# Rows bank, float32 relative scores in row groups, and values for two heads at a time

## The edit

In the distance attention the sums of squares (`rows`) go to the two alternating projection banks, and the second gate projection goes to the bank of the values; ScalarE takes the rows before it inverts the sums of weights, and VectorE clamps once more before it takes the rows. In the relative attention the bf16 parts and their way through DRAM are gone. Queries, keys and positions stay float32 in SBUF in two copies, the second with its halves swapped; keys and positions stand there four times, each time masked to every fourth head, and a product is a float32 matmul on 32 rows, in one of four row groups. The content product now comes five steps after the position product. Values are applied, folded and divided once for two heads, with 9 columns in each of four column groups, and the exponentials have four buffers in place of two.

```diff
-SHARED_BANKS = {("rows",): "sums", ("values", 0): "values", ("values", 1): "sums"}
+SHARED_BANKS = {("gate", 1): "values", ("values", 0): "values", ("values", 1): "sums"}
...
-        name = SHARED_BANKS.get(use[:1] if use[0] == "rows" else (use[0], use[-1]))
+        name = SHARED_BANKS.get((use[0], use[-1]))
...
         bank = bank_of(use)
+        if part == 3 and pr == 1 and u:
+            e.wait_ge(d.gated, 2 * u)
...
     def square_rows(u):
         bank = bank_of(("rows", u))
-        if u >= 3:
-            e.wait_ge(d.sums_logged, u - 2)
         e.wait_ge(d.squared_in, 4 * (u + 1))
...
             e.wait_ge(d.prj_read, PRJ["values", u, 1] + 1)
+            e.wait_ge(d.prj_read, PRJ["gate", u, 1] + 1)
...
             keep_gate(u - 1, 0)
             keep_gate(u - 1, 1)
+        if now:
+            clamp(u, 1)
         if after:
             rows_rest(u + 1)
-        if now:
-            clamp(u, 1)
         if u + 2 < UNITS and (u + 2) % NG == 0:
             keep_x((u + 2) // NG)
+        if before:
+            gate(u - 1, 0)
         if after:
             rows_parts(u + 1)
-        if before:
-            gate(u - 1, 0)
         if now:
             clamp(u, 2)
...
+        if after:
+            rows_high(u + 1)
         if 2 <= u < UNITS + 2:
             invert(u - 2)
-        if after:
-            rows_high(u + 1)
         if b >= 0:
...
-LEAD = 4
+LEAD = 5
 NU, NK = 2, 4
 NE = 8
-SPLITS = ((0, 0, 0, 1, 1, 2), (0, 0, 0, 1, 1, 2), (0, 1, 2, 0, 1, 0))
+
+
...
+def head_of(w):
+    b, at = divmod(w, H1)
+    return b, NR * (at % NR) + at // NR
+
+
+def rows_of(w, copy):
+    g = (w % NR + 2 * copy) % NR
+    return slice(RQ * g, RQ * g + RQ), (w % H1) // NR
+
+
+def pair_at(step):
+
+    w = step - LEAD - 2
+    return w // 2 if 0 <= w < WORK and w % 2 else None
+
+
+def heads_of(pair):
+    b, h = head_of(2 * pair)
+    return b, h, slice(h, h + NR + 1, NR)
...
-    c.PART, c.RES = sb("c_PART", [P, 3, 3, T], BF16), sb("c_RES", [P, 3, T])
-    c.QU, c.QV = sb("c_QU", [P, 2, HB, T], BF16), sb("c_QV", [P, 2, HB, T], BF16)
-    c.KR, c.PR = sb("c_KR", [P, 2, HB // 2, T], BF16), sb("c_PR", [P, H1 // 2, T], BF16)
-    c.V, c.fold = sb("c_V", [P, 2, NT, H1, 32]), sb("c_fold", [P, DH + 1])
-    c.fraw, c.fWT, c.fbb = sb("f_raw", [P, 2, D]), sb("f_WT", [P, 2 * D + NE]), sb("f_bb", [P, 2 * D])
...
+    c.Wq, c.Wk = sb("c_Wq", [P, 2, D]), sb("c_Wk", [P, 2, D])
+    c.Wv, c.Wo = sb("c_Wv", [P, D]), sb("c_Wo", [P, D])
+    c.cols = sb("c_cols", [P, 8])
+    c.mask, c.mask16 = sb("c_mask", [P, NR]), sb("c_mask16", [P, H1])
+    c.bv, c.bo = sb("c_bv", [P, D]), sb("c_bo", [P, D])
+    c.QU, c.QV = sb("c_QU", [P, 2, 2, T]), sb("c_QV", [P, 2, 2, T])
+    c.KM, c.PM = sb("c_KM", [P, 2, 2, NR, T]), sb("c_PM", [P, 2, NR, T])
+    c.V, c.fold = sb("c_V", [P, 2, NT, H1, DV]), sb("c_fold", [P, 2 * DV])
...
-    c.MX, c.EX, c.OT, c.RS = sb("c_MX", [P, 2, NT]), sb("c_EX", [P, 2, NT, T]), sb("c_OT", [P, T]), sb("c_RS", [P, NT])
+    c.MX, c.EX, c.OT, c.RS = sb("c_MX", [P, 2, NT]), sb("c_EX", [P, 4, NT, T]), sb("c_OT", [P, T]), sb("c_RS", [P, NT, 2])
...
-def stack_parts(e, k, c, n):
-    to = k.stack_dram[n].rearrange("(h j e) t -> j h e t", j=6, e=DH)
-    for j, part in enumerate(SPLITS[n]):
-        e.dma_start(to[j], c.PART[:, n, part, :]).then_inc(c.parts_moved, 16)
...
+        own = c.fold[:, DV * (q // 2):DV * (q // 2) + DV]
+        e.affine_select(out=own, in_=own, compare_op=ALU.not_equal, fill=1.0, base=-32 * q, pattern=[[-1, DV]],
+                        channel_multiplier=1).then_inc(c.blank, 1)
...
+    e.tensor_copy(c.cols[:, :], c.j_ps[:, 0:8]).then_inc(c.j_read, 1)
+    e.tensor_reduce(c.mask16[:, :], k.ident.rearrange("p (m e) -> p m e", e=DH), AX_X, ALU.add).then_inc(c.mask_made, 1)
+    e.wait_ge(c.mask_made, 1)
+    e.tensor_reduce(c.mask[:, :], c.mask16.rearrange("p (g r) -> p r g", r=NR), AX_X, ALU.add).then_inc(c.mask_made, 1)
...
+    for copy in range(2):
+        e.wait_ge(c.j_made, J["p", copy] + 1)
+        for r in range(NR):
+            t = e.tensor_scalar(c.PM[:, copy, r, :], c.j_ps, c.mask[:, r:r + 1], None, ALU.mult)
+        t.then_inc(c.j_read, 1)
...
-def split_high(e, c, n, col):
-
-    e.activation(as_tiles(c.PART[:, n, 0, :]), split_view(c, n), ACT.Identity, bias=c.cols[:, col:col + 1]
-                 ).then_inc(c.hi_made[n], 1)
...
-def split_left(e, c, n, col, turn, use):
-    e.wait_ge(c.j_made, J[use] + 1)
-    e.wait_ge(c.hi_made[n], turn + 1)
-    if turn:
-        e.wait_ge(c.low_made[n], turn)
-    return e.scalar_tensor_tensor(as_tiles(c.RES[:, n, :]), split_view(c, n), c.cols[:, col:col + 1],
-                                  as_tiles(c.PART[:, n, 0, :]), ALU.add, ALU.subtract)
-
...
-def split_low(e, c, n, turn):
-    e.wait_ge(c.mid_made[n], turn + 1)
-    e.tensor_tensor(c.PART[:, n, 2, :], c.RES[:, n, :], c.PART[:, n, 1, :], ALU.subtract).then_inc(c.low_made[n], 1)
...
-    def load_stacks(cl):
-        b, half = divmod(cl, 2)
-        i = cl % 2
-        e.wait_ge(c.parts_moved, 128 + 288 * (b + 1))
-        if cl >= 2:
-            e.wait_ge(c.u_made, 4 * HB * (cl - 1))
-            e.wait_ge(c.s_made, 4 * HB * (cl - 1))
-        for odd in range(2):
-            rs = slice(64 * odd, 64 * odd + STACK)
-            for dst, n in ((c.QV[rs, i, odd:HB:2, :], 1), (c.QU[rs, i, odd:HB:2, :], 0), (c.KR[rs, i, :, :], 2)):
-                v = k.stack_dram[n].rearrange("(q o r) t -> o r q t", o=2, r=STACK)[odd]
-                e.dma_start(dst, v[:, half * (HB // 2):(half + 1) * (HB // 2), :]).then_inc(c.stacked[i], 16)
 
...
     def positions(w, n):
-        h, cl, g, use = w % H1, w // HB, w % HB, 4 * w + n
-        if g == 0 and n == 0:
-            e.wait_ge(c.stacked[cl % 2], 96 * (cl // 2 + 1))
-            if cl == 0:
-                e.wait_ge(c.parts_moved, 128)
+        b, copy, use = w // H1, n % 2, 4 * w + n
+        rows, r = rows_of(w, copy)
+        if w % H1 == 0 and n == 0:
+            e.wait_ge(c.j_read, J["q1", b] + 1)
         if use >= 2:
             e.wait_ge(c.u_kept, use - 1)
-        e.matmul(c.u_ps[n % 2], c.QV[:, cl % 2, g, n * P:(n + 1) * P], c.PR[:, h // 2, :], start=True, stop=True
-                 ).then_inc(c.u_made, 1)
+        e.matmul(c.u_ps[n % 2], c.QV[rows, b % 2, copy, n * P:(n + 1) * P], c.PM[rows, copy, r, :],
+                 start=True, stop=True).then_inc(c.u_made, 1)
 
     def scores(w, n):
-        cl, g, use = w // HB, w % HB, 4 * w + n
+        b, copy, use = w // H1, n % 2, 4 * w + n
+        rows, r = rows_of(w, copy)
+        if w % H1 == 0 and n == 0:
+            e.wait_ge(c.j_read, J["k1", b] + 1)
         if use >= 2:
             e.wait_ge(c.mixed, use - 1)
-        e.matmul(c.c_ps[n % 2], c.QU[:, cl % 2, g, n * P:(n + 1) * P], c.KR[:, cl % 2, g // 2, :],
+        e.matmul(c.c_ps[n % 2], c.QU[rows, b % 2, copy, n * P:(n + 1) * P], c.KM[rows, b % 2, copy, r, :],
                  start=True, stop=True).then_inc(c.s_made, 1)
...
-    def apply(w):
-        b, h = divmod(w, H1)
-        e.wait_ge(c.exps_made, 2 * w + 2)
-        if h == 0:
+    def apply(pair):
+        b, h, _ = heads_of(pair)
+        e.wait_ge(c.exps_made, 4 * pair + 4)
+        if pair % (H1 // 2) == 0:
             e.wait_ge(c.j_read, J["v", b] + 1)
-        if w:
-            e.wait_ge(c.ot_made, w)
-        for jb in range(NT):
-            t = e.matmul(c.o_ps[32 * jb:32 * jb + 32, :], c.V[:, b % 2, jb, h, :], c.EX[:, w % 2, jb, :],
-                         start=True, stop=True)
+        if pair:
+            e.wait_ge(c.ot_made, pair)
+        else:
+            e.wait_ge(c.o_blank, 1)
+        for first in (0, 2):
+            for second in range(2):
+                for odd in range(2):
+                    jb, at = first + odd, 32 * (2 * second + odd)
+                    t = e.matmul(c.o_ps[at:at + DV, :], c.V[:, b % 2, jb, h + NR * second, :],
+                                 c.EX[:, (2 * pair + second) % 4, jb, :], start=first == 0, stop=first == 2)
         t.then_inc(c.pv_made, 1)
 
-    def fold(w):
-        e.wait_ge(c.ot_made, w + 1)
-        side(("fold", w))
+    def fold(pair):
+        e.wait_ge(c.ot_made, pair + 1)
+        side(("fold", pair))
         for n in range(NT):
             t = e.matmul(c.n_view[:, n, :], c.OT[:, n * P:(n + 1) * P], c.fold[:, :], start=True, stop=True)
...
-        if half == 0 and w >= 2:
-            e.wait_ge(c.pv_made, w - 1)
-        e.activation(c.EX[:, w % 2, 2 * half:2 * half + 2, :], c.t_ps[:, :, :], ACT.Exp, scale=SCALE, bias=zero
+        if half == 0 and w >= 4 and w % 2 == 0:
+            e.wait_ge(c.pv_made, w // 2 - 1)
+        e.activation(c.EX[:, w % 4, 2 * half:2 * half + 2, :], c.t_ps[:, :, :], ACT.Exp, scale=SCALE, bias=zero
...
-        if name == "q":
-            e.wait_ge(c.hi_made[1], b + 1)
-            split_left(e, c, 0, 0, b, p)
-            split_left(e, c, 1, 1, b, p).then_inc(c.j_read, 1)
-        if name == "k":
```

(124 more changed lines are left out.)

83 lines of the change are left out of this document (15 added, 68 removed).

## The program it belongs to

```python
def _L0_attn_ref(X, W_in, b_in, W_out, b_out):      # 16 heads, 64 channels each for Q, K, V, G
    ...
    Q, K, V, G = jnp.split(P, splits, axis=-1)
    W = jnp.power(EPS + _cdist(Q, K), -P_POW)
    W = W / (EPS + jnp.sum(W, axis=-1, keepdims=True))
    A = jnp.einsum('hbts,hbse->hbte', W, V)
    H = G * A
    ...
def _L1_attn_ref(x, ln_g, ln_b, Wq, bq, Wk, bk, Wv, bv, Wp, Wo, bo, u_bias, v_bias):
    ...
    q = (xn @ Wq + bq).reshape(B, S, H, dh)
    k = (xn @ Wk + bk).reshape(B, S, H, dh)
    v = (xn @ Wv + bv).reshape(B, S, H, dh)
    p = (pe @ Wp).reshape(S, H, dh)
    content = jnp.einsum('bihd,bjhd->bhij', q + u_bias, k)
    pos = jnp.einsum('bihd,jhd->bhij', q + v_bias, p)
    pos = _relative_shift(pos)
    attn = jax.nn.softmax((content + pos) * scale, axis=-1)
    head = jnp.einsum('bhij,bjhd->bihd', attn, v).reshape(B, S, Dm)
    return head @ Wo + bo
```

## The kernel as it stood

| stretch, us | what runs | PE | DVE | ACT | POOL | clock | DMA |
|---|---|---|---|---|---|---|---|
| 520 to 780 | distance attention | 229.14 | 153.34 | 181.22 | 187.14 | 0.92 | 0.09 |
| 1420 to 1680 | relative attention, first heads | 162.22 | 141.64 | 118.50 | 53.81 | 0.77 | 0.82 |
| 1680 to 1940 | relative attention | 208.68 | 199.18 | 156.12 | 53.35 | 0.91 | 0.95 |
| 1940 to 2200 | relative attention | 206.54 | 197.27 | 154.49 | 51.77 | 0.91 | 0.94 |

### One profiled run, no edit

The page is one execution under the profiler, slowest core; times in us unless marked ns, Lnnn a source line. Parts: engine busy times, 40 slices in busy tenths (PEclk is TensorE's granted clock), DMA queues, the critical chain, the costliest instruction groups (busy, mean ns, idle before and its releaser), DMA issues. The chain is left out here.

```text
span 2582.6 us, 31882 instructions
## 1 busy us (share of the span) xinstructions
PE 1965.5 (76%) x10891; PEld 989.4 (38%) x10891; DVE 1632.4 (63%) x3614; ACT 1440.6 (56%) x1707; POOL 1167.9 (45%) x705
## 2 busy tenths in 40 slices
PE   6889898989899898951076257878887877878885
PEld 2234232323233242320055124544545454535453
DVE  4556655556656665628932245868686877777775
ACT  4766666767766666620043145656565656556662
POOL 1777777777777777752088211212121212111220
PEclk9899898989999898975588668989898898989997
DMA  4201001010101010112087399998999898989991
GB/s 96 76 18 31 19 19 30 18 30 14 27 19 31 18 27 18 26 34 49 0 174 140 68 290 326 300 328 274 321 289 319 286 317 298 302 276 313 283 307 45
DMA packets 217227, 377.93 MB, mean 146 GB/s; under 512 B 55622, under 2 KB 153708, under 8 KB 200684
## 3 DMA queue, kind: packets, MB, share of 16 engines
q1 hardware_dynamic: 171756, 235.11, 32.6%
q10 hardware_dynamic: 36864, 134.50, 14.5%
q0 software_dynamic: 8448, 6.30, 1.8%
HBM read 187.60 MB, written 169.87 MB: 138 GB/s over the span
## 5 line engine op out<-in xcount | busy, mean ns | idle before, releaser
L640 POOL TENSOR_TENSOR a_S<-a_S 128x1024 f32<-128x1024 f32 x256 | 476.9, 1894 | 322.1 <-ACT a_S L575 322.1
L1317 POOL TENSOR_SCALAR x<-x,c_MX 128x512 f32<-128x512 f32 x128 | 200.1, 1563 | 882.0 <-DVE c_MX L1667 882.0
L420 DVE TENSOR_SCALAR a_S<-ps 128x1024 f32<-128x1024 f32 x256 | 301.6, 1220 | 213.1 <-PE ps L295 213.1
L1667 DVE CUSTOM_DVE_ANT_0 x<-ps,c_SK 128x512 f32<-128x512 f32 x512 | 333.2, 686 | 141.8 <-DMA c_SK<-shift_dram 69.4
L1507 ACT ACTIVATE c_EX<-ps,eps_cols 128x1024 f32<-128x1024 f32 x256 | 284.6, 1112 | 239.7 <-PE ps L1409 189.1
L1494 ACT ACTIVATE c_U<-ps 128x512 f32<-128x512 f32 x512 | 279.4, 595 | 182.3 <-PE ps L1390 135.8
L1409 PE MATMUL ps<-ident,x 128*128 128x128 f32 x2048 | 293.9, 291 | 80.7 <-issue 39.3
L570 ACT ACTIVATE a_S<-a_S,eps_cols 128x2048 f32<-128x2048 f32 x128 | 249.3, 1995 | 128.0 <-DVE a_S L420 128.0
L1409 PEld LDWEIGHTS ps<-ident,x 128*128 128x128 f32 x2048 | 255.8, 151 | 149.0 <-issue 94.5
L645 POOL TENSOR_TENSOR a_W<-a_S 128x1024 f32<-128x1024 f32 x128 | 312.5, 2472 | 0.0
L295 PE MATMUL ps<-a_QP,a_KP 64*128 64x512 f32 x1024 | 288.6, 687 | 0.0
(11 more groups left out here) (236 smaller groups left out, 2608.4 us busy)
## 6 DMA issues: line engine op xcount, KB each, us to landing
shift_dram<-c_U ACTq DMA_DIRECT2D x256, 513.0 KB, 8.0
c_SK<-shift_dram SPq DMA_DIRECT2D x128, 1024.0 KB, 9.1
stack_dram<-c_PART SPq DMA_DIRECT2D x150, 128.0 KB
a_RR<-a_RC SPq DMA_DIRECT2D x256, 64.0 KB, 2.0
e_W<-in_L_ffn_W SPq DMA_DIRECT2D x48, 256.0 KB, 3.5
j_A<-acc_dram SPq DMA_DIRECT2D x32, 256.0 KB, 12.5
acc_dram<-zeros SPq DMA_DIRECT2D x24, 256.0 KB, 3.5
c_QV<-stack_dram SPq DMA_DIRECT2D x32, 192.0 KB, 12.3
```

Source lines behind the costliest of these rows:

```text
L420: e.tensor_scalar(d.S[:, s, 2 * pr + odd, 2 * half:2 * half + 2, :], score_ps[odd][:, :, :], TINY, None, ALU.max).then_inc(d.clamped, 1)
L640: e.tensor_tensor(w, w, w, ALU.mult).then_inc(d.squared, 1)
L1667: e.tensor_tensor_reduce(c.TS[:, s, n, :], c.c_ps[n % 2], c.SK[:, w % NK, n, :], 1.0, -3.0e38, ALU.add, ALU.max, c.MX[:, s, n:n + 1]).then ...
```

## Forecast, written ahead of the run

The prediction took TensorE to bound the distance attention and the DMA engines the relative attention. Gains of 85 us there, 115 us over seven batches and 35 us at the start sum to 235 us, giving 2335 us, range 2240 to 2445 us.

## Timing with the edit

Faster: a run takes 6.5% less time than it did.

After the change the three runs took 2398.41, 2399.07 and 2413.57 us, against 2570.69 us: a ratio of 0.9354, with a 95% interval of 0.9295 to 0.9413. The span of the profiled execution went from 2582.6 to 2396.6 us. The profiled execution of the kernel before was 14 us slower than its median, so the two spans differ by more than the medians do.

A forecast was written before the change was run, and what follows sets the result against it.

The forecast's parts named there:

- both causes: Distance attention: TensorE's wait for the rows' bank, 85 us; relative attention: parts' writes and stack loads through DMA, 115 us.
- The undersized step: Distance attention: two thirds of TensorE's 4.2 us wait for the rows' bank gained, 2.8 us on 30 units, 85 us.
- 35 us at the start: Start of the relative attention: no parts and stacks needed for the first batch, a gain of 35 us.
- their sum stays about the same: Relative attention: float32 products four times as long as bf16's 0.40 us, but four row groups together keep TensorE's sum.
- the 96 us of TensorE work in a batch: Relative attention: TensorE's 104 us in a batch lose 8 us by halved folds, with products unchanged in sum.
- near 100 us of DMA: Relative attention: DMA time left in a batch of about 131 us once the stacks, up to 24%, are gone.
- an overlap of two: Relative attention: only two float32 products in different row groups run together; the kernel takes about 2500 us.
- The strongest way to slower: Relative attention: float32 products don't overlap, 5 us more TensorE for each of 128 heads, about 2950 us; chance of slower 0.07.

## Looking back

### Why the prediction was right, and where its terms were off

The forecast was 2335 us, with a range of 2240 to 2445 us; 2399 us lies in it, and the change is faster by 6.5% where 9% was forecast. The direction and both causes were right, but the terms were wrong in size, in opposite directions: the distance attention gave more than its term, the relative attention much less. That the total came as close as it did is in part luck.

**The main cause** of the measured outcome is the distance attention. With its part of the change alone the kernel took 2464.3 us against 2579.9 us, 116 us of about 167. The prediction said that TensorE, the limit there, waits 4.2 us in each unit for the bank of the rows, which the inversion frees only behind the sigmoids, and counted two thirds of that, 85 us. The cause is shown: with the banks alone changed the wait at the rows was gone and the kernel took 2508.2 us, 73 us less, near the 85 us. TensorE's idle time up to the end of the distance attention fell from 167 to 100 us, at the same 4513 matmuls. The undersized step was to price that wait alone. Two moves that the sum had no term for gave another 43 us: ScalarE takes the rows ahead of its inversion, and VectorE clamps ahead of the rows. They were not tried one without the other. With them VectorE's wait of 27 us in 260 for the copy of the rows was gone. On TensorE they show less as fewer gaps (10 us) than as shorter matmuls: its busy time fell by 36 us, and a distance matmul took 632 ns on average, 672 ns with the banks alone and 687 ns before, as the granted clock of the stretch rose from 0.92 before to 0.94 and then 0.97. So of the time saved in the distance attention over a third came as shorter matmuls at the higher clock (44 of 121 us up to the end of the stage with this part alone, 40 of 112 us in the whole change). The prediction had no term for it, and no run has the closed gaps at the old clock.

**The relative attention** was to give 150 us: 16.5 us for each of seven batches, and 35 us at the start. (A batch is one of the 8 sequences, 16 heads.) Its own stage became 81 us shorter: a batch went from 131.6 to 123.3 us, half of the forecast, 58 us for seven, and the start and the end gave the other 23 us. Of these 81 us some 15 us are lost ahead of it, where the distance attention and the experts take longer beside the new part. By the difference of ratios about 50 us (33 to 67 us) remain. The step that failed is "their sum stays about the same" for the products on TensorE, and with it the 96 us of TensorE work in a batch; it was 107 us.

- That the traffic of the stacks was a cost was right. With it left out after the first batch, and nothing else changed, the kernel took 2492.3 us against 2579.9 us: 86 us, 11.6 us for a batch. Its size in DMA time was too high. The prediction took up to 24% for it, 32 us of a batch, if the shifted reads cost what the writes of as many bytes cost; without it the DMA engines were busy for 107 us in place of 126, so it was 18 us. After the change near 100 us of DMA were to be left in a batch (94.4% less 24.8% of 131.6 us is 92 us), and with a share of 0.90 of 123.3 us it was 111 us. The reads cost more than the writes: after the change the queue with the reads has 48.7% of the DMA time for 76.6 MB, that with the writes 41.3% for 72.0 MB.
- The float32 products did overlap four ways, but are not as cheap as the bf16 ones. In a dense stretch four of them took 1.07 us, where four bf16 products took 0.86 us: 0.42 us for a head, 6.7 us for a batch. The second projections of queries and keys, which the sum left out, add about 2.2 us (two float32 matmuls of 1.1 us). Halved folds save 8 us and values with 9 columns 4 us (1.20 to 0.95 us for a head). From 106 us to 107 us that leaves about 11 us for the products, an estimate by subtraction; the runs of products added up from the timelines of two batches each give 8 to 9 us. What exceeds 6.7 us lies where the four don't start together, or where the granted clock is at its lower level; how much is which was not measured.
- Of the 50 us of the whole part, 38 us (22 to 54 us) hang on the pairs: with the values applied, folded and divided for one head at a time the kernel took 2453.3 us against 2582.4 us, and a batch got 5.3 us more TensorE work, 7.2 us more VectorE work, and 6.5 us longer.
- After the change the DMA engines, with which the prediction began, do not set the pace. With half of the shifted read, and a DMA share of 0.70 for 0.90, a batch lost only 2.1 us. More work on TensorE is paid: with two row groups in place of four TensorE became busy for 137 of 142 us, and the kernel took 2561.3 us against 2570.9 us, so that the whole gain but 10 us was gone. Less work on it was not gained: with bf16 products a batch took 123.6 us. So the pace is TensorE's together with the waits around it, as far as the runs show it. The prediction gave about 2500 us for an overlap of two, 165 us over its forecast; the step from four groups to two cost 157 us, so this price was right, and the 60 us between 2500 and 2561 us are those by which the forecast itself was too low.

The strongest way to slower, products that don't overlap, did not come about. The Trainium skill says in "TensorEngine Tiling (Array Packing)", Key Properties, that different tiles can load weights and multiply in parallel; the timeline agrees, with four products in 1.07 us where two groups took 1.91 us. The same section of the Trainium skill says that changing the tiling mode drains the engine. A pass in the middle of a run of two-group products starts 0.43 us behind the last, but at both ends, beside full-array matmuls, the step is 0.52 to 0.53 us; this fits such a drain of about 0.1 us at each end and would be the 0.2 us between 1.07 us and the 0.86 us of two bare passes. It is not shown to be the drain: in the kernel before, a full-array float32 product after a wait, with no change of mode, also took 0.96 us to the start of the next instruction (at 1790.27 us), and 0.86 us right behind other products (at 1798.45 us).

It stays open why a batch with bf16 products was not shorter: TensorE's busy time fell to 94 us, its granted clock to 0.83, and all else on TensorE took 80 us in place of 69 us. How fast the kernel is with cheaper products at an unchanged clock was not measured. The five steps between the two products in place of four were not tried by themselves. In the trace the issue of the shifted read waited 431 us in 520 us for a score buffer, 59 us before, but VectorE, which waited 31.8 us for those reads before, no longer waits for them.

### What to carry to other kernels

An engine that waits for a bank pays for the place of the freeing instruction in another engine's queue; moving the use to another bank and moving the waited-for work ahead in its queue are two gains, here 73 and 43 us, and both are to be counted. Where the engine is near its limit, closing its gaps can raise its granted clock as well: the same matmuls took 987 us of busy time before and 947 us after. Removing a DMA round trip is worth what it had on the path only if the compute that takes its place costs less on the engine that is next to limit: price it with the edges of each run of tiled matmuls (1.07 us for four, not 0.86 us). When two engines are both within 20% of the stage, add up the work of each by rows of after-like shapes, and expect the stage to end above the higher sum. By how much is not a constant: a batch was 15 to 17 us longer than TensorE's busy time after the change, with half of the shifted read and with the pairs undone, but 5 us with two row groups, 30 us with bf16 products and 26 us before the change.

### What the runs showed of the hardware

- Four float32 matmuls of 32 rows and 512 columns in four row groups, in four banks, run at about the pace of one: from the start of the first to the start of what follows 1.07 us for all four, against 0.96 us for one full-array float32 matmul of 512 columns (the projection at 1773.14 us of the kernel after). In two row groups the same four took 1.91 us.
- Less work on TensorE can lower its clock. With bf16 products the granted clock in the relative attention was 0.83 in place of 0.96, a mix of the two levels of 1.2 and 2.4 GHz. The rest of TensorE's work took 80 us of a batch in place of 69 us, and no time was gained.
- In the distance attention the reverse was seen: with the gaps gone the granted clock between 520 and 780 us went from 0.92 to 0.95 with the banks alone and to 0.99 with the new order too, and over the whole stage the same 4513 matmuls took 987, 978 and 943 us of TensorE's time.
